# An audio tower on one core: array tiles for the small products, one bank for both batches, and a new order of all operations

### Which function is being tuned?

```python
y = conv(x, w, stride 2, 5 taps, depthwise) + b          # 32 x 375 x 64
h = prelu((y - mean(y)) * rsqrt(var(y) + 1e-3) * gamma + beta)
q, k, v = split(layernorm(h) @ W_qkv + b_qkv)
q, k = q - mean(q), k - mean(k)                          # over the channels
q2, k2 = q*q / (sum(q*q) + 1e-7), k*k / (sum(k*k) + 1e-7)
k2, q2 = k2 / norm(k2, over tokens), q2 / norm(q2, over channels)
h = h + (v + q2 @ (k2.T @ v) / sqrt(375)) @ W_out + b_out
f = layernorm(h)
p = softmax(relu(f @ r1 + rb1) @ r2 + rb2)               # 6 experts
top_w, top_i = top_k(p, 2); g = softmax(top_w)
out = h + sum over the two experts e of
      g[e] * (relu(relu(f @ w1[e] + b1[e]) @ w2[e] + b2[e]) @ w3[e] + b3[e])
```

### What does the change do?

All engines' lists are written anew. What they hold otherwise:

- Queries: one 64-column weight, the two batches in the two column halves of the array, both results in one bank; one square and one fourth power for both batches. The router does the same with 32 columns.
- Second expert layer: each of the four 64x64 blocks (two experts, two batches) is a product in a quarter of the array; no block-diagonal product any more. In the second batch the two experts change places, so pick, b2 and w3 come in two layouts.
- Third layer: w3 is now the stationary operand, 64 columns, one batch per column half, with 375 moving columns; the result is copied and turned back by three transposes, and VectorE (before: GpSimd) adds it to the residual.
- The norms of q and k are products of their own, with a small constant operand, and the products with v and with kv take two batches in one.
- Tiles have two slots. The way from the first norm to the turned second norm lies in one step for a pair.

```diff
 # TensorE, queries
-queries(a, F, 0)   # split_product(bx[:, 0:T], l1, Q0, 128, h_): 128 columns, one batch
...
-queries(a, F, 1)
+for part, weight in enumerate((stack_hi, stack_lo)):
+    for b in range(2):
+        i = nc.tensor.matmul(bx[b * C:(b + 1) * C, 0:T], weight[:, Q0:Q0 + C],
+                             l1[:, 1 - slot, b * NT:(b + 1) * NT, :], start=part == 0, stop=part == 1)
 # TensorE, second expert layer
-nc.tensor.matmul(bh[i % 2][:, 0:T], w2[:, j, :], e1[:, j, b * NT:(b + 1) * NT, :],
-                 start=True, stop=True).then_inc(E2P.sem, 1)
+for b, odd in ((0, 0), (0, 1), (1, 1), (1, 0)):
+    rows, at_ = slice(C * odd, C * odd + C), slice(C * (odd ^ b), C * (odd ^ b) + C)
+    i = nc.tensor.matmul(bh[b][at_, 0:T], w2[rows, 0, C * odd:C * odd + C],
+                         e1[rows, slot, 0, b * NT:(b + 1) * NT, :], start=True, stop=True)
 # TensorE, third layer
-for g in range(half * NT, (half + 1) * NT):
-    dst = bt[0:TP, g * C:(g + 1) * C]
-    nc.tensor.matmul(dst, gateT[:, slot, g, :], b3_parts[:, :], start=True, stop=False)
-    for j in range(J):
-        i = nc.tensor.matmul(dst, e2g[:, j, g, :], w3[:, j, :], start=False, stop=j == J - 1)
+for b in range(2):
+    nc.tensor.matmul(bt[b * C:(b + 1) * C, 0:T], b3_parts[:, :],
+                     gateT[:, 1 - slot, b * NT:(b + 1) * NT, :], start=True, stop=False)
+for j in range(J):
+    for b in range(2):
+        i = nc.tensor.matmul(bt[b * C:(b + 1) * C, 0:T], w3[:, b, j, :],
+                             e2g[:, 1 - slot, j, b * NT:(b + 1) * NT, :], start=False, stop=j == J - 1)
...
+for j in range(NT):
+    i = nc.tensor.transpose(bt[0:TP, j * 128:(j + 1) * 128], e_out[:, slot, j, :], ident)
 # TensorE, attention
-nc.tensor.matmul(bs[:, h_ * (C + 1):(h_ + 1) * (C + 1)], kk[:, g, :, :], v1[:, 1 - slot, g, :], ...)
+for j in range(NT):
+    i = nc.tensor.matmul(bs[0:TP, AT0 + 2 * j:AT0 + 2 * j + 2], q4[:, 1 - slot, j, :], batches[:, :], ...)
...
+    i = nc.tensor.matmul(bs[:, 128:129], k4[:, 1 - slot, 2 * j:2 * j + 2, :], tokens[:, :], ...)
...
+    i = nc.tensor.matmul(bs[:, 0:128], k2[:, 1 - slot, 2 * j:2 * j + 2, :], v[:, 1 - slot, j, :, :], ...)
...
+    i = nc.tensor.matmul(bt[0:TP, j * 128:(j + 1) * 128], q2[:, 1 - slot, j, :], kvn[:, 1 - slot, :], ...)
 # GpSimd, the order of one step (p1 is the pair of the attention)
-low2(m) low1(a) q_power(b) plus_v(b) y_copy(m) bn_power(f) k_power(a) ln2_power(b) ln1_power(f) y_add(n)
+ln1_power(p1) low1(p1) k_power(p1) y_copy(p3) q_power(p1) plus_v(p1) bn_power(p0) ln2_power(p1) low2(p1)
 # VectorE, new
+V.tensor_tensor(y_out[:, slot, :, :, :], bt[0:TP, 0:384].rearrange("p (j b c) -> p b j c", j=NT, b=2),
+                y_out[:, slot, :, :, :], ALU.add).then_inc(RESIDUAL_ADDED.sem, 1)
 # the loop
-first = 6
-for s in range(first): peeled(s)
+for s in range(4): peeled(s)
```

More of the change, by code:

```diff
@@ L31, in at, with __init__ @@
         return len(self.steps) * pair + self.steps[step]
[L34 to L42, removed]
+class Done:
+    def __init__(self, sem):
+        self.sem = sem
+    def at(self, pair):
+        return pair + 1
 def audio_tower(nc, x, w, const, out, E, H, RH, TAPS):
@@ L125, in audio_tower @@
         x_in = sb("x_in", [TP, 2, NX, 2, C])
[L126 to L131, removed]
-        hb = sb("hb", [128, 2, NT, TP])
[L133 to L140, removed]
-        ks = sb("ks", [TP, 3, G])
[L142 to L146, removed]
+        xT = sb("xT", [128, 2, TIN + 4])
+        y = sb("y", [128, 2, T])
+        stats = sb("stats", [128, 2, 6])
+        bn = sb("bn", [128, 2, 12])
+        yn = sb("yn", [128, 2, NT, TP])
+        h = sb("h", [128, 2, NT, TP])
+        hb = sb("hb", [128, 2, NT, TP])
+        sq1 = sb("sq1", [TP, 2, G * C])
+        hc = sb("hc", [TP, 2, G * C])
+        ln1 = sb("ln1", [TP, 2, 3, G])
+        t1 = sb("t1", [TP, 2, G, C])
+        hl1 = sb("hl1", [TP, 2, G, 2, C], F16)
+        l1 = sb("l1", [128, 2, G, TP], F16)
+        k_sq = sb("k_sq", [TP, 2, NT, 2, C])
+        ks = sb("ks", [TP, 3, G])
+        k2 = sb("k2", [TP, 2, G, C])
+        k4 = sb("k4", [TP, 2, G, C])
+        v = sb("v", [TP, 2, NT, 2, C])
+        q2 = sb("q2", [128, 2, NT, TP])
+        q4 = sb("q4", [128, 2, NT, TP])
+        kn = sb("kn", [128, 2])
+        kvn = sb("kvn", [128, 2, 128])
         at = sb("at", [TP, 2, G])
-        att = sb("att", [TP, G, C])
-        att_v = sb("att_v", [TP, G, C])
+        att = sb("att", [TP, 2, G, C])
+        att_v = sb("att_v", [TP, 2, G, C])
         h2 = sb("h2", [TP, 2, G, C])
@@ L152, in audio_tower @@
         ln2 = sb("ln2", [TP, 8, G])
[L153 to L159, removed]
+        t2 = sb("t2", [TP, 2, G, C])
+        hl2 = sb("hl2", [TP, 2, G, 2, C], F16)
+        l2 = sb("l2", [128, 2, G, TP], F16)
+        rh = sb("rh", [128, 2, NT, TP])
+        rt = sb("rt", [TP, 2, 9, G, E])
+        rs = sb("rs", [TP, 2, 10, G])
         gate_wide = sb("gate", [TP, (G - 1) * GATES + 128], F16)
@@ L175, in audio_tower @@
         bh = [bank(f"bh{i}") for i in range(2)]
+        logits = bs[0:TP, LG0:LG0 + G * E].rearrange("p (g e) -> p g e", e=E)
         s_c = sem("columns_in")
@@ L185, in audio_tower @@
         stored = [sem(f"stored{i}") for i in range(2)]
[L188 to L211, removed]
@@ L212, in audio_tower @@
-        YS = Count(sem("residual_added"), 1)
-        YR = Count(sem("residual_copied"), 1)
+        X_TURNED0 = Done(sem("x_turned0"))
+        X_COPIED0 = Done(sem("x_copied0"))
+        X_TURNED1 = Done(sem("x_turned1"))
+        X_COPIED1 = Done(sem("x_copied1"))
+        TAP0 = Done(sem("tap0"))
+        TAP1 = Done(sem("tap1"))
+        TAP2 = Done(sem("tap2"))
+        TAP3 = Done(sem("tap3"))
+        TAP4 = Done(sem("tap4"))
+        BN_STATS = Done(sem("bn_stats"))
+        BN_AGGR = Done(sem("bn_aggr"))
@@ new lines, in audio_tower @@
+        BN_MEAN = Done(sem("bn_mean"))
+        BN_DEV = Done(sem("bn_dev"))
+        BN_VAR_C = Done(sem("bn_var_c"))
+        BN_VAR = Done(sem("bn_var"))
+        BN_VAR_EPS = Done(sem("bn_var_eps"))
+        BN_RSTD = Done(sem("bn_rstd"))
+        BN_SCALE = Done(sem("bn_scale"))
+        BN_SHIFT0 = Done(sem("bn_shift0"))
+        BN_SHIFT = Done(sem("bn_shift"))
+        NORMED = Done(sem("normed"))
+        PRELU = Done(sem("prelu"))
+        CENTRED1 = Done(sem("centred1"))
+        SQUARED1 = Done(sem("squared1"))
@@ new lines, in audio_tower @@
+        MOVED1 = Done(sem("moved1"))
+        SUM1 = Done(sem("sum1"))
+        VAR1 = Done(sem("var1"))
+        RSTD1 = Done(sem("rstd1"))
+        SCALED1 = Done(sem("scaled1"))
+        HIGH1 = Done(sem("high1"))
+        LOW1 = Done(sem("low1"))
+        L1_TURNED = Done(sem("l1_turned"))
+        L1_COPIED = Done(sem("l1_copied"))
+        QUERIES = Done(sem("queries"))
+        Q_SQUARED = Done(sem("q_squared"))
+        Q_FOURTH = Done(sem("q_fourth"))
+        KEYS_VALUES0 = Done(sem("keys_values0"))
@@ new lines, in audio_tower @@
+        VALUES0 = Done(sem("values0"))
+        KEYS_VALUES1 = Done(sem("keys_values1"))
+        K_SQUARED1 = Done(sem("k_squared1"))
+        VALUES1 = Done(sem("values1"))
+        K_SUM = Done(sem("k_sum"))
+        K_EPS = Done(sem("k_eps"))
+        K_RECIP = Done(sem("k_recip"))
+        K_NORMED = Done(sem("k_normed"))
+        K_FOURTH = Done(sem("k_fourth"))
+        KV_PRODUCT = Done(sem("kv_product"))
+        K_FOURTH_SUM = Done(sem("k_fourth_sum"))
+        K_CLAMPED = Done(sem("k_clamped"))
@@ new lines, in audio_tower @@
+        K_RLEN = Done(sem("k_rlen"))
+        KV_NORMED = Done(sem("kv_normed"))
+        Q_NORM = Done(sem("q_norm"))
+        ATTENDED = Done(sem("attended"))
+        Q_CLAMPED = Done(sem("q_clamped"))
+        Q_RLEN = Done(sem("q_rlen"))
+        ATT_SCALED = Done(sem("att_scaled"))
+        PLUS_VALUES = Done(sem("plus_values"))
+        H2 = Done(sem("h2"))
+        STATS2 = Done(sem("stats2"))
+        DM2 = Done(sem("dm2"))
+        SM2 = Done(sem("sm2"))
+        DM_SQUARED2 = Done(sem("dm_squared2"))
@@ new lines, in audio_tower @@
+        VAR2 = Done(sem("var2"))
+        MEAN2 = Done(sem("mean2"))
+        VAR_EPS2 = Done(sem("var_eps2"))
+        RSTD2 = Done(sem("rstd2"))
+        CENTRED2 = Done(sem("centred2"))
+        NORMED2 = Done(sem("normed2"))
+        HIGH2 = Done(sem("high2"))
+        LOW2 = Done(sem("low2"))
+        L2_TURNED = Done(sem("l2_turned"))
+        L2_COPIED = Done(sem("l2_copied"))
+        RESIDUAL_COPIED = Done(sem("residual_copied"))
+        ROUTER_PRODUCT = Done(sem("router_product"))
+        ROUTER_RELU = Done(sem("router_relu"))
@@ new lines, in audio_tower @@
+        LOGITS = Done(sem("logits"))
+        LARGEST = Done(sem("largest"))
+        SHIFTED = Done(sem("shifted"))
+        EXP = Done(sem("exp"))
+        EXP_SUM = Done(sem("exp_sum"))
+        MARKED1 = Done(sem("marked1"))
+        FIRST1 = Done(sem("first1"))
+        ONE1 = Done(sem("one1"))
+        SECOND = Done(sem("second"))
```

(176 more changed lines are left out.)

1386 lines of the change are left out of this document (570 added, 816 removed).

### What did one profiled run look like?

One profiled execution on the slowest core, in us unless ns is written; L12 is line 12 of the kernel. 1 busy time (PEld: TensorE's weight loads), 2 busy tenths in 40 slices (PEclk: granted clock), 3 DMA queues, 4 the chain that ended last, 5 costly groups with the idle time before them and its releaser, 6 DMA issues.

```text
span 406.1 us, 9479 instructions
## 1 busy us (share of the span) xinstructions
PE 355.6 (88%) x2678; PEld 285.0 (70%) x2678; DVE 296.2 (73%) x1158; ACT 279.5 (69%) x583; POOL 160.4 (39%) x165
## 2 busy tenths in 40 slices
PE   0436787999999999999999999999999999999994
PEld 0324575767878787868687878787877787777564
DVE  5445466678787888889797978887888886757540
ACT  1355446597787878787878787879696967646540
POOL 0040425161717172635354453536271718062100
PEclk9999555699999999999999999999999999999998
DMA  5112101000110102020202020202020000000000
GB/s 124 45 34 43 24 16 38 2 1 2 30 30 24 36 19 42 6 51 2 54 0 57 0 57 0 57 0 57 0 52 5 19 0 21 2 19 2 19 21 21
DMA packets 29437, 10.44 MB, mean 26 GB/s; under 512 B 24814, under 2 KB 29286, under 8 KB 29414
## 3 DMA queue, kind: packets, MB, share of 16 engines
q1 hardware_dynamic: 28866, 9.86, 10.4%
q10 hardware_dynamic: 548, 0.30, 0.3%
HBM read 7.09 MB, written 3.07 MB: 25 GB/s over the span
## 4 chain that ended last, share of the span: by engine, by line
PE 77%; DVE 7%; ACT 6%; issue 4%; DMA 2%; POOL 1%; SPq 0%; POOLq 0%; ACTq 0%; DVEq 0%
PE bt L486 16%; PE bh L401 11%; PE bt L537 6%; PE bs L578 5%; PE bs L632 5%; PE bh L379 4%; PE bh L380 4%; PE bx L653 4%; PE bl L371 4%; PE bx L424 3%; PE bk L417 3%; ACT e L685 2%; DVE kk L1105 2%; DMA x_in<-x_dram 2%; PE bk L455 2%
## 5 line engine op out<-in xcount | busy, mean ns | idle before, releaser
L685 ACT ACTIVATE e<-bh,cols 128x375 f32<-128x375 f32 x192 | 101.0, 571 | 5.3 <-PE bh L380 2.2
L401 PE MATMUL bh<-e,w 128*128 128x375 f32 x192 | 74.7, 485 | 0.1
L486 PE MATMUL bt<-w,e2g 128*125 128x64 f32 x576 | 72.6, 277 | 0.0
L486 PEld LDWEIGHTS bt<-w,e2g 128*125 128x125 f32 x576 | 69.1, 189 | 0.6
L917 DVE TENSOR_TENSOR e2g<-e,bk 128x375 f32<-128x375 f32 x96 | 51.8, 542 | 6.6 <-PE bk L417 4.7
L326 POOL TENSOR_TENSOR bn<-bn,minus_half 128x1 f32<-128x1 f32 x16 | 8.9, 558 | 85.7 <-DVE bn L1126 85.7
L905 DVE SCALAR_TENSOR_TENSOR y<-xT,cols,y 128x375 f32<-128x375 f32 x64 | 38.9, 607 | 4.6 <-ACT y L774 2.9
L379 PE MATMUL bh<-l,stack_hi 128*128 128x375 f16 x96 | 31.7, 331 | 8.7 <-ACT e L685 8.6
L336 POOL TENSOR_TENSOR kn<-kn,minus_half 64x2 f32<-64x2 f32 x16 | 11.1, 697 | 69.2 <-DVE kn L1228 69.2
L401 PEld LDWEIGHTS bh<-e,w 128*128 128x128 f32 x192 | 32.5, 190 | 6.3 <-issue 0.7
L424 PE MATMUL bx<-const_in,x_in 125*128 125x125 f32 x96 | 18.8, 312 | 17.9 <-DMA x_in<-x_dram 10.4
(11 more groups left out here) (159 smaller groups left out, 886.2 us busy)
## 6 DMA issues: line engine op xcount, KB each, us to landing
x_in<-x_dram SPq DMA_DIRECT2D x32, 187.5 KB
out_dram<-y_out SPq DMA_DIRECT2D x32, 93.8 KB
stack<-stack_dram SPq DMA_DIRECT2D x1, 336.0 KB
const_in<-squares_const SPq DMA_DIRECT2D x1, 192.0 KB, 2.4
w<-w_dram ACTq DMA_DIRECT2D x1, 192.0 KB
w<-w_dram SPq DMA_DIRECT2D x1, 96.0 KB
head<-head_dram ACTq DMA_DIRECT2D x1, 48.2 KB
pick_in<-pick_const ACTq DMA_DIRECT2D x1, 36.0 KB
```

Of the source, the lines that this page charges most:

```text
L401: nc.tensor.matmul(bh[i % 2][:, 0:T], w2[:, j, :], e1[:, j, b * NT:(b + 1) * NT, :], start=True, stop=True).then_inc(E2P.sem, 1)
L486: i = nc.tensor.matmul(dst, e2g[:, j, g, :], w3[:, j, :], start=False, stop=j == J - 1)
L685: nc.scalar.activation(dst[:, j, b * NT:(b + 1) * NT, :], bh[i % 2][:, 0:T].rearrange("p (j t) -> p j t", j=NT), ACT.Relu, bias=bias[:, j: ...
```

### What were the times without the change?

| | before |
|---|---|
| median of 3 runs | 407.75 us (407.12 to 410.58) |
| profiled execution, its own time | 407.97 us |
| its span | 406.1 us, 9,479 instructions |
| TensorE products / weight loads | 355.6 us (88%) / 285.0 us (70%) |
| VectorE / ScalarE / GpSimd | 296.2 us (73%) / 279.5 us (69%) / 160.4 us (39%) |
| mean granted TensorE clock | 0.947 |
| chain that ended last, by engine | PE 77%, DVE 7%, ACT 6%, issue 4% |

### What did the forecast say?

The prediction took TensorE to bound the kernel before, the way between the norms after: a pair from 20.8 to about 19.9 us, 14 us in 16 pairs, plus some 8 us from early stretch and drain, gives 386 us, between 358 and 418.

### Faster or slower?

Change in run time: +7.0%.

The kernel after takes 437.19 us (median of 4 runs, 434.02 to 439.88), against 409.16 us before on the same chip: ratio 1.070, 95% interval 1.065 to 1.076. It is 7% slower. The profiled execution spans 437.7 us.

A forecast was written before the change was run, and what follows sets the result against it.

The forecast's parts named there:

- TensorE loses work, to about 17 us a pair: Steady part: side-by-side quarter and column tiles about halve second and third layers; TensorE falls to 17 us a pair.
- VectorE needs about 17.8 us a pair: Steady part: VectorE loses nothing and takes the last addition over from GpSimd, so needs about 17.8 us a pair.
- The way between the norms repeats in series, which gives 19.5 to 20 us a step: First norm's power to second norm's low half, in series every step: 18.5 us, with hops between engines 19.5 to 20.
- The clock: Early stretch at clock 0.58, where products take longest: with the drain, some 8 us of gain.
- Some 8 us from the early stretch and the drain: Outside the steady steps: the early stretch at clock 0.58 and the drain give some 8 us more gain.
- The way to the slower side: tiles one after another, 470 us: Second layers double, 4.7 us a pair more, in all about 4 us a pair, 470 us; slower at all: 0.20.
- a cap on the gain only: The way between the norms, 19.5 to 20 us a step, limits a pair's gain to 20.8 to about 19.9 us.

### Why was the prediction wrong?

The main cause: the rewrite puts a pair's whole way from the first norm to the second into one step, where it repeats in series, and TensorE and VectorE take turns on this circuit instead of working side by side on different pairs. While VectorE works, TensorE runs out of work for 2 us, and its clock halves just after. Behind the first three steps, a step takes 23.91 us instead of 21.10, 34 us in twelve steps. Two measurements carry this. With that gap filled by ten useless products the kernel took 418.4 us instead of 437.2: so about 19 us, 1.75 us of each of these steps, are the slow clock. With the gap filled and one addition of GpSimd left out as well, it took 405.6 us: steps at full clock went from 22.0 to 21.3 us when VectorE's stretch went from 5.98 to 5.25, so this stretch lies on what sets the step. The circuit was tested at this one link only, and the attention was not put back into two steps: that the one step is what makes the circuit long is argued, not shown.

- *TensorE loses work, to about 17 us a pair.* Right in kind. The tiles run side by side: at full clock eight quarter products take 0.86 us, where the kernel before took 1.43 us for the four block-diagonal ones that they replace, and twelve column products of the third layer take 2.08 us. The size was off by a tenth: with the batch variance moved ahead on VectorE, a stretch of 22 us, about one step, at clock 0.99 showed 18.68 us of TensorE. That is 18.6 us a step against 20.5 before (97% of 21.13), a relief of about 2 us, where more than 3 were forecast; the new reductions for the norms took 1.6 us a pair at full clock, not 1.2.
- *VectorE needs about 17.8 us a pair.* Low by about 1 us. The 17.8 were the kernel before's own share, with nothing for the addition that VectorE takes over (0.55 us). With the gap filled a stretch of 22 us, about one step at full clock, showed 18.95 us, in which one routing operation takes 0.88 us instead of 0.20 beside GpSimd's addition.
- *The way between the norms repeats in series, which gives 19.5 to 20 us a step.* The form held: with the gap filled, the way from GpSimd's power (the reciprocal root) for the first norm to the end of the low half of the second took 21.7 us (260.58 to 282.26 us), and the next pair's power started 0.35 us after it. Its length is the step of the prediction that failed. The sum took the links alone, and only 3 us of products, which no row gave; between the copy of the turned first norm and the scaled attention alone (264.85 to 273.75 us) some 5.6 us are this pair's own products. Besides, each engine's list is in order, and other pairs' operations stand between the links: VectorE runs 6.0 us without a pause from the scaled attention to the gates, some 2.9 of them for other pairs, and from the start of the transposes of the second norm to that of the next first norm TensorE has 4.0 us of products (282.32 to 286.30 us), 3.5 of them other than these transposes. The step at full clock came to 21.95 us where about 19.9 were forecast, longer than the 21.13 us that most later steps of the kernel before took with TensorE 97% busy.
- *The clock.* This was the second term that failed: the forecast took the slow clock of the early stretch (0.58 in 35 to 60 us before) as a gain to come, and put the slow clock of the steady part at nothing. It was 0.77 to 0.93 in the steady stretches after, and cost the 1.75 us a step. Taking TensorE off the bound was what brought the idle time, and the idle time brought the slow clock.
- *Some 8 us from the early stretch and the drain.* About 2 us came of it. The drain, from the last pair's first norm on, shrank from 63.4 to 42.7 us, 20.7 less, but the start grew by 1.1 us and the first three steps by 17.5, from 58.4 to 75.8 us; no run was made on these. The expected gain of clock did not come: in the first step after, the same products started 0.11 us apart (33.77 and 33.87 us) that later started 0.06 apart (84.96 and 85.02), though the profile's clock reads 1.00 in both places.
- *The way to the slower side: tiles one after another, 470 us.* It did not happen. The kernel got slower by another way, one that the prediction had on its table as a cap on the gain only.

The trial of the third layers ahead of the variance product (440.2 us, no gain) shows that the gap isn't a misplaced instruction: it came back as 2.49 us in front of the gates, and the clock fell behind it.

### What carries over to other kernels?

When the engine that sets the time is relieved, sum the longest closed way from one step to the next along each engine's list, with the other pairs' operations that stand in between, and not the links alone; if two engines alternate on it, their times add. Take the products on it from rows, as the other links. Ask what TensorE does while the other one works: if nothing, price the clock too. A useless product in the gap is a cheap test of that, and moving an instruction is not, since the gap may move along. Look at the first steps by themselves: a mean over all steps hid 17.5 us there.

### What did the runs show of the hardware?

The clock fell behind an idle time of about 2 us: in the kernel after, TensorE was busy 0.00 and 0.12 us in two successive microseconds at clock 1.00, and some 1.5 us after the gap the clock went to 0.50 for about 3 us, while TensorE was fully busy. With the gap filled that stretch stayed at 1.00. In some steps the clock fell a second time, behind the products of one and two columns for the norms of k and q (0.50 from 162 to 165 us, for one); with the gap filled this was left in two of the twelve later steps, which took 22.9 us instead of 22.0. What set it off was not tested.

A VectorE operation that starts while GpSimd adds two tiles can wait for its end, even a tiny one: 0.92 us for 36 elements a partition (0.20 without the addition), and 0.79 us for one element a partition when that was put there. The Trainium skill, page "SBUF — State Buffer", section "SBUF: two separate sides", says that VectorE and GpSimd share a port pair as an exclusive lock, which a VectorE operation with two inputs in SBUF needs. The trace agrees there: the 0.92 us operation ended at 262.20 us, just behind the addition at 262.14 us, and with the variance moved ahead it was the variance that paid. It does not agree everywhere: beside GpSimd's power, 1.64 us from 265.20 us on by the profile, VectorE's operations of two inputs kept their 0.19 to 0.23 us.

The kernel before seems to have had the same stall in another place; no run was made on it:

```profile
L1030 DVE TENSOR_TENSOR t<-hc,ln x16: 558/1350/1362, 28.2 to 338.7; 125x384 f32<-125x384 f32 x16
```

This normalize took 0.56 us at the least and 1.35 at the median, and in the steps looked at it began 0.07 to 0.19 us behind the start of GpSimd's last addition. In the kernel after, which has that addition on VectorE, it takes 0.56 us.
